# Late tables in six parts, row loads behind the tile loads, and a combination four buffers deep

### Which function is being tuned?

```python
x = x + conv(_gn(x))
t = _to_tokens(x)
t = t + attention(_ln_t(t))
flat = _ln_t(t)
top_vals, top_idx = jax.lax.top_k(flat @ Wr, 2)
top_w = jax.nn.softmax(top_vals, axis=-1)
# gates holds top_w at top_idx and zero elsewhere
for e in range(8):
    hdn = jax.nn.gelu(flat @ W1[e] + b1[e], approximate=False)
    out = out + gates[:, e:e + 1] * (hdn @ W2[e] + b2[e])
x = _from_tokens(t + out, x)
```

### Which lines change?

- The late tables are made in six parts, at tiles 26 to 31, in place of one piece at tile 26.
- The eight pad writes are issued one per tile from tile 44 on, in place of all at tile 44.
- For the last two images the subtraction that gives the low half of the rows is done by VectorE, in place of GpSimd.
- GpSimd waits for VectorE's result once for two tiles.
- The row reads of images 0 to 5 are issued behind the last tile load; those of images 6 to 12 follow when the first product of the last tile is done, and the last three when everything is scattered.
- The combination has four buffers for sums, PSUM and outputs in place of two, and the sums run two images ahead. The outputs lie where the activations of the tiles were.

```diff
-FETCH_AT = tuple(range(94, 94 + 2 * FETCHED, 2))
+SUM_DEEP, SUM_AHEAD = 4, 2
+LATE_PARTS = 6
...
-        ysum = w2_place[0:TT, 0:2 * NT * P].rearrange("p (u t d) -> p u t d", u=2, t=NT)
-        o = w2_place[:, 2 * NT * P:2 * NT * P + 2 * L].rearrange("p (u l) -> p u l", u=2)
+        ysum = w2_place[0:TT, 0:SUM_DEEP * NT * P].rearrange("p (u t d) -> p u t d", u=SUM_DEEP, t=NT)
+        o = seen_g[:, 0:2 * SUM_DEEP * L].bitcast(F32).rearrange("p (u l) -> p u l", u=SUM_DEEP)
...
             for t in range(AHEAD, TILES):
-                if t == PADS_AT:
-                    place_pads()
+                if PADS_AT <= t < PADS_AT + E:
+                    place_pad(t - PADS_AT)
...
                 load_tile(t)
-                if t == FETCH_AT[0]:
-                    for b in range(STORE_BATCHES):
-                        sp.wait_ge(S[f"stored_{b}"], 32 * store_uses(b, KNOWN))
-                if t in FETCH_AT:
-                    load_y(FETCH_AT.index(t))
+            for b in range(STORE_BATCHES):
+                sp.wait_ge(S[f"stored_{b}"], 32 * store_uses(b, KNOWN))
+            for i in range(FETCHED):
+                load_y(i)
+            sp.wait_ge(S["h_ready"], 2 * TILES)
+            for i in range(FETCHED, EARLY_IMAGES):
+                load_y(i)
             for b in range(STORE_BATCHES):
                 sp.wait_ge(S[f"stored_{b}"], 32 * store_uses(b))
-            for i in range(FETCHED, IMAGES):
+            for i in range(EARLY_IMAGES, IMAGES):
                 load_y(i)
...
             def store_tile(t):
                 place, slot = t // DEEP % STORE_BATCHES, t % DEEP
-                gate("y_copied", t + 1)
+                if t % 2 == 0:
+                    gate("y_copied", min(t + 2, TILES))
...
-            def turn_sum(i, j, u):
-                if some(i - 1):
-                    pe.wait_ge(S["o_ready"], i - 1)
+            def turn_sum(i):
+                if some(i + 1 - SUM_DEEP):
+                    pe.wait_ge(S["o_ready"], i + 1 - SUM_DEEP)
                 pe.wait_ge(S["ysum_ready"], i + 1)
...
                     if t == at + 9:
                         place(z_link, i, i % 2, pa)
-                if t == LATE_TABLES_AT:
-                    late_tables()
+                        dve.wait_ge(S["hi_ready"], i + 1)
+                        V.tensor_tensor(rows[:, i % 2, :, P:2 * P], xf[:, :, :], rows[:, i % 2, :, 0:P], ALU.subtract).then_inc(S["lo_ready"], 1)
+                if LATE_TABLES_AT <= t < LATE_TABLES_AT + LATE_PARTS:
+                    late_tables(t - LATE_TABLES_AT)
...
-            sum_rows(0, 0, 0)
-            sum_rows(1, 0, 1)
-            add_rows(0, 0, 0)
-            add_rows(1, 0, 1)
-            for j in range(1, PAIRS):
-                sum_rows(2 * j, j, 0)
-                sum_rows(2 * j + 1, j, 1)
-                add_rows(2 * j, j, 0)
-                add_rows(2 * j + 1, j, 1)
+            for i in range(SUM_AHEAD):
+                sum_rows(i)
+            for i in range(IMAGES):
+                if i + SUM_AHEAD < IMAGES:
+                    sum_rows(i + SUM_AHEAD)
+                add_rows(i)
```

More of the change, by code:

```diff
@@ L231, in build @@
             "dest_ready", "y_ready", "y_copied", "stored_0", "stored_1", "stored_2", "stored_3",
-            "yl_loaded_0", "yl_loaded_1", "yl_loaded_2", "yl_loaded_3", "yl_loaded_4", "yl_loaded_5", "yl_loaded_6", "yl_loaded_7", "ysum_ready", "yt_ready", "o_ready", "out_0", "out_1",
+            "yl_loaded_0", "yl_loaded_1", "yl_loaded_2", "yl_loaded_3", "yl_loaded_4", "yl_loaded_5", "yl_loaded_6", "yl_loaded_7", "ysum_ready", "yt_ready", "o_ready", "out_0", "out_1", "out_2", "out_3",
         )}
@@ L371, in load_tile, with place_pad @@
                 sp.dma_start(fld[:, half, slot, :, :], xs16[bass.ds(tiles_at[t], TILE), 2 * P:ROW].bitcast(F32).rearrange("(s p) c -> p s c", p=P)).then_inc(S[f"fields_{half}"], 16)
[L373 to L377, removed]
+            def place_pad(e):
+                if e == 0:
+                    sp.wait_ge(S["tables_late"], 1)
+                place = table(mybir.EngineType.SP, pad_at, e, 1, XROWS - TILE)[0]
+                sp.dma_start(xs[bass.ds(place, TILE), :].rearrange("(s p) c -> p s c", p=P), pad_rows[:, :, :].bitcast(U32)).then_inc(S["padded"], 16)
             y_img = ys.rearrange("(b p r) d -> b p (r d)", b=IMAGES, p=TT)
@@ L488, in body, with rows_whole @@
                 i, j, u = step.image(4)
-                low_rows(i, u)
+                pool.wait_ge(S["hi_ready"], i + 1)
+                G.tensor_tensor(rows[:, u, :, P:2 * P], xf[:, :, :], rows[:, u, :, 0:P], ALU.subtract).then_inc(S["lo_ready"], 1)
+                rows_whole(i)
                 for t in range(NT):
                     send_rows(u, t)
-            def low_rows(i, u):
-                pool.wait_ge(S["hi_ready"], i + 1)
-                G.tensor_tensor(rows[:, u, :, P:2 * P], xf[:, :, :], rows[:, u, :, 0:P], ALU.subtract).then_inc(S["lo_ready"], 1)
+            def rows_whole(i):
                 gate("lo_ready", i + 1)
@@ L519, in _ @@
                     if t == at:
-                        low_rows(i, i % 2)
+                        rows_whole(i)
                     if at < t <= at + NT:
@@ L792, in _ @@
                 output(t)
-            def turn_sum(i, j, u):
-                if some(i - 1):
-                    pe.wait_ge(S["o_ready"], i - 1)
+            def turn_sum(i):
+                if some(i + 1 - SUM_DEEP):
+                    pe.wait_ge(S["o_ready"], i + 1 - SUM_DEEP)
                 pe.wait_ge(S["ysum_ready"], i + 1)
                 for t in range(NT):
-                    last = T.transpose((pa, pb)[u][:, t * P:t * P + TT], ysum[:, u, t, :], ident[0:TT, 0:TT])
+                    last = T.transpose(psum[i % SUM_DEEP][:, t * P:t * P + TT], ysum[:, i % SUM_DEEP, t, :], ident[0:TT, 0:TT])
                 last.then_inc(S["yt_ready"], 1)
[L803 to L807, removed]
+            for i in range(IMAGES):
+                turn_sum(i)
         @block.scalar
@@ L967, in _ @@
                     gate_tanh(q, half)
[L970 to L976, removed]
+            for i in range(IMAGES):
+                act.wait_ge(S["o_ready"], i + 1)
+                act.dma_start(out_img[i], o[:, i % SUM_DEEP, :]).then_inc(S[f"out_{i % SUM_DEEP}"], 16)
+            for u in range(SUM_DEEP):
+                act.wait_ge(S[f"out_{u}"], 16 * IMAGES // SUM_DEEP)
         @block.vector
@@ L1277, in summed, with tile_experts, tile_rows @@
                 link(V.tensor_reduce(into, sums, AX.X, ALU.add))
-            def tile_table(link, ends, skips, t0, count, first, runs):
+            def tile_experts(link, ends, t0, count, runs):
+                ended = tbig[:, 0, 0:count * runs].rearrange("p (t e) -> p t e", e=runs)
+                link(V.tensor_tensor(ended, bc_last(tile_no[:, 0:count], runs), bc_mid(ends, count), ALU.is_ge))
+                V.tensor_reduce(tile_expert[:, t0:t0 + count], ended, AX.X, ALU.add)
+            def tile_rows(link, skips, t0, count, first, runs):
                 ended = tbig[:, 0, 0:count * runs].rearrange("p (t e) -> p t e", e=runs)
                 skipped = tbig[:, 1, 0:count * runs].rearrange("p (t e) -> p t e", e=runs)
-                link(V.tensor_tensor(ended, bc_last(tile_no[:, 0:count], runs), bc_mid(ends, count), ALU.is_ge))
-                V.tensor_reduce(tile_expert[:, t0:t0 + count], ended, AX.X, ALU.add)
                 link(V.tensor_tensor(skipped, ended, bc_mid(skips, count), ALU.mult))
@@ L1304, in early_tables @@
                 V.tensor_tensor(used[:, 1:E], tsmall[:, 5, 1:E], tsmall[:, 5, 0:E - 1], ALU.subtract)
-                tile_table(link, tsmall[:, 4, :], tsmall[:, 3, :], 0, EARLY, 0.0, E)
+                tile_experts(link, tsmall[:, 4, :], 0, EARLY, E)
+                tile_rows(link, tsmall[:, 3, :], 0, EARLY, 0.0, E)
                 V.tensor_scalar(tile_w[:, 0:EARLY], tile_expert[:, 0:EARLY], float(E - 1), None, ALU.min).then_inc(S["tables_early"], 1)
                 dve.wait_ge(S["tables_early"], 1)
[L1309 to L1328, removed]
@@ new lines, in _, with late_tables @@
+            late_link = Chain("dve_tab", 0)
+            def late_tables(part):
+                link, runs = late_link, 2 * E
+                starts, ends = late[:, 0, :], late[:, 1, 0:runs]
+                if part == 0:
+                    V.memset(starts[:, runs:runs + 1], 0.0)
+                    V.tensor_copy(starts[:, 0:E], used[:, 0:E])
+                    counts(link, early_base[:, :], 0, ALU.is_gt, late[:, 0, E:runs])
+                    V.tensor_copy(late[:, 1, 0:E], late[:, 0, E:runs])
+                elif part == 1:
+                    counts(link, base[:, :], 0, ALU.is_gt, late[:, 1, E:runs])
+                elif part == 2:
+                    V.tensor_tensor(late[:, 2, 0:runs], ends, starts[:, 0:runs], ALU.subtract)
+                    link(V.tensor_tensor(late[:, 3, 0:runs], starts[:, 1:runs + 1], ends, ALU.subtract))
```

(27 more changed lines are left out.)

### What does the profiler show before the change?

One profiled execution on the slowest core, in us unless ns is written; L12 is line 12 of the kernel. 1 busy time (PEld: TensorE's weight loads), 2 busy tenths in 40 slices (PEclk: granted clock), 3 DMA queues, 4 the chain that ended last, 5 costly groups with the idle time before them and its releaser, 6 DMA issues.

```text
span 1088.3 us, 20110 instructions
## 1 busy us (share of the span) xinstructions
PE 797.3 (73%) x6460; PEld 577.9 (53%) x6460; DVE 600.6 (55%) x1802; ACT 471.3 (43%) x922; POOL 494.3 (45%) x503
## 2 busy tenths in 40 slices
PE   0899797778877788776748867668888788888624
PEld 0456454444544355444527745557777677777513
DVE  4577676556665467545563625364444444545547
ACT  1255355333553245433435716335555555656200
POOL 4001544455444553455544565655555555565400
PEclk9999988889888898888667968878999999999855
DMA  8212111212212121111113322323533333358294
GB/s 245 48 31 74 31 61 64 71 31 71 65 62 74 30 68 60 52 61 31 56 45 82 63 60 61 63 55 69 104 76 76 67 73 73 72 125 181 76 301 170
DMA packets 123037, 86.52 MB, mean 79 GB/s; under 512 B 96483, under 2 KB 105191, under 8 KB 122946
## 3 DMA queue, kind: packets, MB, share of 16 engines
q1 hardware_dynamic: 106034, 52.86, 20.5%
q0 software_dynamic: 13888, 26.03, 8.4%
q10 hardware_dynamic: 3024, 6.43, 1.7%
HBM read 30.50 MB, written 35.48 MB: 61 GB/s over the span
## 4 chain that ended last, share of the span: by engine, by line
PE 48%; issue 19%; DVE 15%; another core or an unknown queue 8%; ACT 5%; DMA 3%; POOL 1%; DVEq 0%; ACTq 0%; POOLq 0%
PE pair_a L560 13%; PE pair_d L766 11%; PE pair_b L749 5%; PE pair_c L749 5%; DMA out<-w 3%; PE pair_c L591 2%; DVE p_area L1139 2%; DVE xb_x L1362 2%; ACT xb_x L939 2%; ACT seen_g L871 2%; PE pair_d L631 1%; PE pair_c L646 1%; PE pair_b L586 1%; PE pair_d L660 1%
## 5 line engine op out<-in xcount | busy, mean ns | idle before, releaser
L512 POOL DMA_INDIRECT expert_rows<-conv_y,dest x210 | 215.8, 1028 | 193.7 <-DVE conv_y L1378 140.9
L560 PE MATMUL pair_a<-conv_y,p_area 128*128 128x392 f16 x864 | 200.9, 369 | 76.5 <-issue 76.3
L502 POOL DMA_INDIRECT dispatched_rows<-p_area,pos x224 | 211.5, 944 | 97.4 <-issue 66.3
L766 PE MATMUL pair_d<-w,xb_x 128*128 x2520 | 191.5, 225 | 33.1 <-issue 32.5
L766 PEld LDWEIGHTS pair_d<-w,xb_x 128*128 128x128 f16 x2520 | 163.8, 101 | 45.4 <-issue 40.3
L939 ACT ACTIVATE xb_x<-seen_g 128x512 f16<-128x512 f32 x210 | 120.6, 625 | 137.5 <-remote 119.1
L560 PEld LDWEIGHTS pair_a<-conv_y,p_area 128*128 128x128 f16 x864 | 87.3, 106 | 165.9 <-issue 125.2
L1378 DVE TENSOR_TENSOR conv_y<-pair_d,share 128x256 f32<-128x256 f32 x105 | 44.3, 422 | 196.7 <-remote 166.7
L1362 DVE TENSOR_TENSOR xb_x<-seen_g,xb_x 128x512 f16<-128x512 f32 x210 | 136.4, 690 | 28.5 <-ACT xb_x L939 22.0
L749 PE MATMUL pair_c<-xrt,w 128*128 128x256 f16 x624 | 93.2, 290 | 25.1 <-issue 24.8
L749 PE MATMUL pair_b<-xrt,w 128*128 128x256 f16 x636 | 86.3, 281 | 18.5 <-issue 16.1
(11 more groups left out here) (223 smaller groups left out, 1186.9 us busy)
## 6 DMA issues: line engine op xcount, KB each, us to landing
xb_x<-in_x SPq DMA_DIRECT2D x32, 392.0 KB, 3.7
p_area<-expert_rows SPq DMA_DIRECT2D x12, 784.0 KB, 13.3
t_all<-p_area SPq DMA_DIRECT2D x16, 392.0 KB, 2.9
out<-w ACTq DMA_DIRECT2D x16, 392.0 KB, 2.9
t_all<-in_L_ffn_W SPq DMA_DIRECT2D x16, 256.0 KB, 6.1
dispatched_rows<-p_area,pos POOLq DMA_INDIRECT x224
expert_rows<-conv_y,dest POOLq DMA_INDIRECT x210
w<-expert_rows SPq DMA_DIRECT2D x4, 784.0 KB, 8.6
```

The costliest lines, as they stand in the source:

```text
L502: pool.indirect_dma_start(xs, bass.IndirectOffsetOnAxis(ap=pos[:, u, t, k:k + 1].bitcast(U32), axis=0), rows[:, u, t, :].bitcast(U32), Non ...
L512: pool.indirect_dma_start(ys, bass.IndirectOffsetOnAxis(ap=dest[:, place, slot, s:s + 1].bitcast(U32), axis=0), y[:, t % STORE_DEEP, s, :] ...
L560: last = T.matmul(pa[:, h * BANK:h * BANK + HALF], tap_diag[:, wp, tap, :], padx[:, xp, u, ky + 14 * h:ky + 14 * h + 14, kx:kx + SIDE], st ...
L766: last = T.matmul(dst, ghl[:, t % 2, gp, f * TILE + s * P:f * TILE + (s + 1) * P], w2[:, wp, bass.ds(w0 + f * P, P)], start=False, stop=(f ...
```

### How fast was the old version?

| | before |
|---|---|
| median of 3 runs (range) | 1080.97 us (1076.96 to 1084.15) |
| profiled execution, its own time | 1090.09 us |
| its span in the profile | 1088.3 us |
| TensorE, VectorE, ScalarE, GpSimd busy | 73%, 55%, 43%, 45% of the span |
| tile stage, about 640 to 1022 us | TensorE's granted clock 0.72 to 1.00 by 30 us stretch |
| combination, 1022 to 1088 us | VectorE busy 40.0 of 66 us, DMA engines 0.70 of the time |

### Faster or slower?

The kernel now needs 0.66% more time.

| | before | after |
|---|---|---|
| median (range of 31 runs each) | 1081.82 us (1076.56 to 1090.21) | 1091.12 us (1079.87 to 1101.85) |
| ratio, 95% interval | 1 | 1.0066 (1.0046 to 1.0086) |
| profiled execution, its own time | 1090.09 us | 1087.29 us |
| its span | 1088.3 us | 1085.5 us |
| first to last tile result copied by VectorE | 587.5 to 1022.8 us | 583.9 to 1034.2 us |

The profiled execution of before is one of its longest and that of after one of its shorter ones, so the spans hide the loss; the stages inside them don't. (The first tile's result is copied at 587.5 us in the kernel before, so the first tiles overlap the last images, ahead of the 640 us given above.) After the last tile result the changed kernel needs 14.2 us less.

The account below looks back on a forecast made before the run. Time on the path that sets the end was seen in the combination, set by VectorE, and the late tables. 14 + 5 + 1 - 1 = 19 us off 1080.97 gave 1062 us, between 1048 and 1076 us 8 times in 10.

Parts of the forecast that it names:

- The combination loses 14 us: Combination, last 66 us: earlier row loads and four buffers leave VectorE 8 us idle in place of 22.6, minus 14 us.
- The paired GpSimd wait brings and costs nothing: Tile stage: one GpSimd wait for two tiles changes nothing, since GpSimd doesn't set the end there.
- The late tables in six parts bring 5 us: Tables at 722.1 to 731.2 us, TensorE waiting 6.58: parts partly fit VectorE's slack, minus 5; held subtractions plus 1.
- the forecast 4 us: Late tables in six parts, minus 5 us, with VectorE's two subtractions for the held images, plus 1 us.
- Moving the early row loads out of the tile loop brings 1 us: Tile loop: six early row loads moved behind the tile loads give perhaps 1 us.
- The strongest way to the other side: Combination and tables: late loads delay sums and outputs, table parts stall six tiles, 1093 us; slower by over 1%: 0.06.
- 15 had been forecast for them: Combination, minus 14 us, and the six early row loads moved behind the tile loads, perhaps 1 us.

### Why was the prediction wrong?

The main cause: GpSimd's single wait for two tiles makes it issue four indirect scatters back to back every time, and TensorE, which waits for none of them, is held up by such runs. The kernel before with that one wait changed and nothing else measured 1.0222 of its time (1.0150 to 1.0294); the changed kernel with it undone measured 0.9831 (0.9772 to 0.9891). The whole change measured 1.0066 (1091.12 us, where 1062 us had been forecast).

- *The combination loses 14 us, as VectorE's idle time falls from 22.6 to 8 us.* Right. From the last tile to the end it took 51.4 us in place of 65.6, which is 14.2 us, and VectorE stood idle for 9.1 us. The row loads put the transfers into the stretch in which nearly nothing had moved, and four buffers left VectorE 9.1 us of waiting for stores. With the combination and the row loads alone the kernel measured 0.9845 of its time; the buffers and the loads were not tried apart.
- *The paired GpSimd wait brings and costs nothing, since GpSimd doesn't set the end there.* This is the step that failed. That TensorE waits for none of GpSimd's scatters is true. But here an engine off the path held one on it without any wait between them. With runs of two scatters TensorE lost 0.00 to 0.23 us behind each, with runs of four 0.95 to 1.23 us, with runs of eight (one wait for four tiles) 3.96 us. One wait for each tile leaves some runs at two; one wait for two tiles leaves none. The later start of the scatters isn't the reason: with the paired wait kept and a memset of 0.98 us before the second tile's scatters, which start later still, the kernel measured 0.9777 of the time before. The trace of the kernel before held the sign: its own runs of two had 0.00 us of gaps, its runs of four 1.03 us.
- *Whether the gaps are the whole loss* (no step of the prediction, but it belongs to the one that failed). Not quite. Between the traces of before and after a tile grew by 0.20 us (3.72 to 3.91, rounded) and the counted gaps by 0.11 us (0.47 to 0.58); the granted clock differs too, 0.99 and 0.97. With the wait undone the clock is the same 0.97 as in the changed kernel and a tile is again 0.20 us shorter: 0.11 us of that is TensorE's idle time (0.61 in place of 0.71) and 0.09 us its busy time (3.11 in place of 3.20). A chain in pieces counts as longer, which may be most of the second part: in the changed kernel 12 matmuls take 0.83 us in one piece (995.20 us) and 0.22, 0.28 and 0.66 us in three pieces (998.66, 999.39 and 1000.80 us).
- *The late tables in six parts bring 5 us, of which VectorE's subtractions for the held images take back 1.* Not seen. The gap of 6.58 us behind the tables is gone, but the kernel with tables, pads and held subtraction (and without the paired wait) measured 0.9831, the one without them 0.9845, and the intervals overlap almost wholly; four runs of each can't tell the forecast 4 us from nothing. The traces speak against the 5 us. With the tables in one piece, tiles 24 to 36 took 61.1 us in the kernel before, 57.4 with the paired wait alone and 52.5 with the combination and the row loads alone; in six parts, 51.5 us in the changed kernel, 54.4 with the wait undone and 58.8 with the memset between the scatters. With the tables in one piece, the runs with the paired wait alone and with the combination and the row loads alone have no gap of TensorE over 1.3 us behind them. The 6.58 us stood in one execution, 8 us above its kernel's median, and were taken for a standing cost.
- *Moving the early row loads out of the tile loop brings 1 us.* Not seen. With them moved, tiles 88 to 104 took 54.8 us (combination and row loads alone), 58.5 us (paired wait undone) and 59.7 us (the whole change); with the loads among them, 56.7 us in the kernel before.
- *The strongest way to the other side: loads that start late make the sums wait, and the tables stall six tiles.* That would have given 1093 us, close to the measured 1091.12 us, but neither happened: no sum of the changed kernel had to wait for its rows (0.0 us idle before them), and no gap of TensorE of over 2 us stood at the tables.

With that wait undone the ratio was 0.9831, where 1062 of 1081 us (0.982) had been forecast for the whole change. That the two agree so closely is in part luck: the combination and the row loads alone gave 0.9845, about 17 us where 15 had been forecast for them, and made up for tables that brought less.

The trace of the kernel before shows a larger case of the same pattern. In its first 580 us GpSimd sends the rows of the images in 14 runs of 13 or 14 scatters (and one alone), and TensorE's gaps without a wait add up to 81.4 us there; all of them lie inside such a run or less than 3 us behind its end. Nearly all stand before the convolution's matmuls (a row of the whole span):

```profile
L560 PE MATMUL pair_a<-conv_y,p_area 128*128 128x392 f16 x864 | 200.9, 369 | 76.5 <-issue 76.3
```

No run changed those scatters, and the convolution's chains fall into the same part of each round, so this is a coincidence in time and not a shown cause.

The Trainium skill, in "Runtime: NRT & Kernel Launch", section "Instruction fetch mechanics", says that instructions are fetched in blocks of 16 KiB and that the cost of crossing a block boundary is mostly hidden. By that rule the gaps shouldn't come from fetching, and the traces agree as far as they show it, without ruling it out: between 740 and 1030 us they have 28 packets of 16 KB on the instruction queue q8 before and 27 after (and 11 and 9 smaller ones on q14), fewer than the 57 and 78 gaps counted from tile 35 to 104, and the DMA view of the changed kernel from 998 to 1001 us, where TensorE stood still for 2.1 us in all, has packets of the two other kinds alone:

```profile
q0 software_dynamic: 67, 0.13, 13.1%
q1 hardware_dynamic: 272, 0.00, 4.9%
```

What holds TensorE's issue during a long run of scatters stays open: no run separates GpSimd's own work on a scatter (the 0.97 us bars) from the writing of its rows. A kernel that leaves scatters out was not tried.

### What carries over to other kernels?

Fewer waits on an engine off the path are not free of risk: they bunch its work, and bunched indirect DMAs can hold another engine that waits for none of them, here by 1.2 us of gaps for each four in a row. Look for idle time put down to "issue" in the middle of chains of matmuls, line it up with the start of each run of DMAs on GpSimd, and count by run length before deciding that an engine's timing is free. A gap seen once in one trace is a weak ground for a term of a sum; compare the same stretch in a second trace first.

### What was not expected of the hardware?

- TensorE's gaps depend on the length of GpSimd's run of scatters far more than on the number of scatters: the number for a tile is the same, two, in all these kernels, and the gaps for a tile range from 0.38 us (mostly runs of two) to 0.98 us (runs of eight).
- More work on GpSimd made the kernel faster: a memset of 0.98 us for every two tiles, which only breaks the runs, took the changed kernel from a ratio of 1.0066 to 0.9777.
- The granted clock fell where the gaps were many: with runs of eight and 3.96 us of gaps behind each, it was 0.76 on average from 740 to 1020 us, that is between its levels of 1.2 and 2.4 GHz (0.5 and 1), against 0.97 in the changed kernel. It fell once for each run, 17 times for 17 runs.
- TensorE starts again in steps. In one run of eight scatters (906 to 916 us) its matmuls resume at 910.47, 911.90, 913.37, 914.84, 915.55, 916.27 and 917.70 us, 0.7 or 1.4 to 1.5 us apart. In the changed kernel, tiles 35 to 104, all 45 spacings of under 2.5 us between two such restarts lie from 0.69 to 0.77 or from 1.41 to 1.48 us, whichever scatter and whichever chain. What comes in these steps is not shown.
